# A routed mixture of experts on one core: order of ScalarE's and VectorE's work in the expert loop, ring lengths, turn of the sum loads, one wait

## What was changed

Four things. On ScalarE, `e_high(q + 2)` now stands ahead of the sigmoid of pair q; on VectorE, `e_gated(q)` stands ahead of `e_low(q + 2)`. The payload ring grows from 16 to 20 pairs, and `ys` from 24 to 28 tiles. A sum of the first pass is loaded behind the payload of three pairs later, where it was ten; the rows that pad the second pass are written at every other pair; and the adds of the second pass begin 7 pairs late, where it was 9, and catch up by four adds in three pairs, where it was two in one. In the routing, the last step's choice of experts waits for one step's scattered rows fewer.

```diff
--- before.py
+++ after.py
@@ -1430,7 +1430,7 @@
 
             def choose_experts(s, u):
                 link = pick_c.link
-                wait(dve, row_out, 16 * TILES * s)
+                wait(dve, row_out, 16 * TILES * min(s, STEPS - 2))
                 rank(s8m[:, :, :], EXPERTS, gt8, ge8, rt.lt8, cnt8)
                 wait(dve, rank_done, s)
                 for k in range(NSLOT):
@@ -1640,8 +1640,8 @@
     NT = ROUTED // 128 + EXPERTS - 1
     PAIRS = NT // 2
     NP, NALL = NSLOT * PAIRS, NSLOT * NT
-    RING, YS, RL, SEMS = 16, 24, 24, 4
-    AFTER, HELD = 10, 9
+    RING, YS, RL, SEMS = 20, 28, 24, 4
+    AFTER, HELD = 10, 7
     PL = 2 * RING
     GROUP = 4
     assert NT % GROUP == 0
@@ -1705,15 +1705,18 @@
                 sp.dma_start(pay[bass.ds(row, 128), :], T["pads"][128 * e:128 * e + 128, :]).then_inc(pad_in, 16)
                 sp.dma_start(sofar[bass.ds(row, 128), :], T["pads"][128 * e:128 * e + 128, 0:D]).then_inc(pad_in, 16)
 
+            sums = 0
             for q in range(NP + AFTER):
-                if RING <= q < RING + EXPERTS:
-                    second_pads(q - RING)
                 if q == PAIRS:
                     sp.wait_ge(pad_in, 32 * EXPERTS)
                 if q < NP:
                     load(q)
-                if q >= AFTER:
-                    load_sum(q - AFTER)
+                while sums < max(min(q - 2, PAIRS), q - AFTER + 1):
+                    load_sum(sums)
+                    sums += 1
+                if 16 <= q < 16 + 2 * EXPERTS and q % 2 == 0:
+                    second_pads((q - 16) // 2)
+            assert sums == NP
 
         @block.tensor
         def _(pe):
@@ -1805,10 +1808,11 @@
                     m = EM + 2 * (q % 2)
                     act.activation(ep[:, q % 2, :, :, :].rearrange("p t k c -> p t (k c)"), pm[:, m:m + 2, 0:192],
                                    ACT.Copy).then_inc(h1_done, 1)
+                if q + 2 < NP:
+                    e_high(q + 2)
+                if q < NP:
                     act.wait_ge(xg_done, q + 1)
                     act.activation(es[:, q % 2, :, :], ep[:, q % 2, :, 0, :], ACT.Sigmoid, scale=ALPHA).then_inc(sg_done, 1)
-                if q + 2 < NP:
-                    e_high(q + 2)
                 if 1 <= q <= NP:
                     act.wait_ge(gt_done, q)
                     wait(act, y_done, q - 2)
@@ -1884,16 +1888,16 @@
                     e_sum, 1)
 
 
-            turn = lambda q: q + 3 if q < PAIRS else max(q + 3, PAIRS + HELD + (q - PAIRS) // 2)
+            turn = lambda q: q + 3 if q < PAIRS else max(q + 3, PAIRS + HELD + 3 * (q - PAIRS) // 4)
             e_low(0)
             e_low(1)
             for q in range(NP + 3):
                 if q < NP:
                     e_product(q)
+                    e_gated(q)
                     if q + 2 < NP:
                         e_low(q + 2)
-                    e_gated(q)
-                for k in range(max(q - HELD, 0), q):
+                for k in range(max(q - HELD, 0), min(q, NP)):
                     if turn(k) == q:
                         e_add(k)
```

## The computation

```python
def swiglu(h):
    xg = jnp.minimum(h[..., ::2], LIMIT)
    xl = jnp.clip(h[..., 1::2], -LIMIT, LIMIT)
    return xg * jax.nn.sigmoid(ALPHA * xg) * (xl + 1.0)

def expert_ffn(x, W1, B1, W3, B3, W2, B2):
    h1 = jnp.einsum('td,edh->teh', x, W1) + B1
    h3 = jnp.einsum('td,edh->teh', x, W3) + B3
    g = swiglu(h1 * h3)
    return jnp.einsum('tei,eid->ted', g, W2) + B2
...
routed = jnp.einsum('ted,te->td', per_expert, combine)   # combine: weights of the 2 chosen experts
out = routed + shared_ffn(xt, ...)
```

## Baseline

| what | value |
|---|---|
| time, median of 3 runs | 1790.28 us (1788.51 to 1791.78) |
| the profiled execution: its own time, its span | 1786.43 us, 1784.6 us |
| busy: PE, PEld, DVE, ACT, POOL | 92%, 88%, 72%, 52%, 37% |
| share of the 16 DMA engines, 1580 to 1600 us | 0.70, at 207 GB/s |
| granted TensorE clock, 1560 to 1680 us | 1.00 |
| first product and last addition of the expert stage (DVE) | 1481.59 us, 1773.3 us |

### One profiled run, no edit

One profiled execution on the slowest core, in us unless ns is written; L12 is line 12 of the kernel. 1 busy time (PEld: TensorE's weight loads), 2 busy tenths in 40 slices (PEclk: granted clock), 3 DMA queues, 4 the chain that ended last, 5 costly groups with the idle time before them and its releaser, 6 DMA issues. The chain is left out here.

```text
span 1784.6 us, 36261 instructions
## 1 busy us (share of the span) xinstructions
PE 1640.5 (92%) x11974; PEld 1573.2 (88%) x11974; DVE 1277.5 (72%) x3850; ACT 934.1 (52%) x1912; POOL 657.6 (37%) x733
## 2 busy tenths in 40 slices
PE   8999899999999999999999999999998618899896
PEld 6999899989999999999999999999998517788785
DVE  7777466767777777777777777777777736677775
ACT  2445445555655555555565555555554405456464
POOL 1444121323443323343323344332334342454555
PEclk9999999999999999999999999999999759999998
DMA  7974322253223223323223322322323235664572
GB/s 276 301 237 156 89 48 54 75 173 92 74 79 82 69 66 89 84 73 85 77 61 81 92 76 78 84 71 63 89 77 114 90 101 171 190 202 143 174 219 77
DMA packets 225630, 202.13 MB, mean 113 GB/s; under 512 B 93438, under 2 KB 209720, under 8 KB 225032
## 3 DMA queue, kind: packets, MB, share of 16 engines
q1 hardware_dynamic: 196200, 149.12, 30.2%
q0 software_dynamic: 17232, 40.12, 6.2%
q10 hardware_dynamic: 12016, 10.59, 1.8%
HBM read 116.60 MB, written 80.45 MB: 110 GB/s over the span
## 5 line engine op out<-in xcount | busy, mean ns | idle before, releaser
L1039 ACT ACTIVATE qk<-fr 128x384 f32<-128x384 f32 x276 | 135.4, 492 | 145.4 <-PE fr L831 138.5
L1205 POOL DMA_INDIRECT m_pay<-pz,idx x138 | 136.8, 992 | 144.2 <-issue 137.2
L1184 POOL TENSOR_TENSOR rstd<-ve,mhalf 128x3 f32<-128x3 f32 x46 | 41.3, 897 | 391.6 <-DVE ve L115 391.6
L883 PE MATMUL bk<-wo,o_hi 96*128 96x384 f32 x483 | 142.8, 359 | 0.0
L509 PE MATMUL acc<-wk,xb 128*128 128x194 f32 x784 | 140.0, 332 | 2.5 <-DMA xb<-in_xw 2.3
L870 PEld LDWEIGHTS bk<-bd,v 128*96 128x96 f32 x1104 | 130.0, 165 | 11.4 <-DVE bd L1306 6.4
L870 PE MATMUL bk<-bd,v 128*96 128x128 f32 x1104 | 134.0, 276 | 6.1 <-DVE bd L1306 6.1
L925 PE MATMUL bk<-lin,hT 128*128 128x192 f32 x828 | 138.4, 326 | 0.8 <-ACT hT L1043 0.8
L925 PEld LDWEIGHTS bk<-lin,hT 128*128 128x128 f32 x828 | 135.2, 190 | 1.1 <-ACT hT L1043 1.1
L1522 DVE SCALAR_TENSOR_TENSOR logit<-lg,pos 32x256 f32<-32x256 f32 x276 | 115.6, 419 | 25.0 <-PE lg L902 11.6
L509 PEld LDWEIGHTS acc<-wk,xb 128*128 128x128 f32 x784 | 127.8, 190 | 3.2 <-DMA xb<-in_xw 2.6
(11 more groups left out here) (322 smaller groups left out, 4961.4 us busy)
## 6 DMA issues: line engine op xcount, KB each, us to landing
xb<-in_xw SPq DMA_DIRECT2D x49, 512.0 KB, 4.9
m_pl<-m_pay SPq DMA_DIRECT2D x152, 130.0 KB, 2.1
rel_d<-relp SPq DMA_DIRECT2D x69, 252.0 KB
m_rl<-m_sofar SPq DMA_DIRECT2D x152, 96.0 KB
qk<-qk SPq DMA_DIRECT2D x276, 48.0 KB
pos<-rel_d SPq DMA_DIRECT2D x69, 128.0 KB, 4.6
h<-hs SPq DMA_DIRECT2D x23, 288.0 KB, 3.8
hres<-hs SPq DMA_DIRECT2D x23, 288.0 KB, 3.2
```

Source lines behind the costliest of these rows:

```text
L883: m = pe.matmul(bank[:, 0:2 * D], o_hi[:, t, hd, :], wo[:, hd, :], start=False, stop=(hd == HEADS - 1))
L1039: act.activation(out, inp, func, **kw).then_inc(front_free, 1)
L1205: pool.indirect_dma_start(pay[:, :], bass.IndirectOffsetOnAxis(ap=idx[:, t, slot:slot + 1], axis=0), pz[:, u, t, :], None).then_inc(scat, 16)
```

## Forecast, written ahead of the run

The prediction took TensorE to become the expert stage's limit at 3.04 us a pair. Savings of 38 + 6 + 4 = 48 us from 1790.3 us gave 1742 us, between 1730 and 1764 us.

## Timing with the edit

The edit saved 2.3% of the run time.

| | before | after |
|---|---|---|
| time, median of 4 runs | 1791.03 us (1788.51 to 1793.18) | 1750.11 us (1747.64 to 1751.34) |
| span of the profiled execution | 1784.6 us | 1748.5 us |

The ratio is 0.977, with a 95% interval of 0.9753 to 0.9787. That is 40.9 us less, where 48 us were forecast; 1750 us lies inside the range of 1730 to 1764 us. The two profiled executions differ by only 36.1 us, largely because the unchanged routing steps of the one after, from the second on, happened to run 3.65 us later.

What follows compares the result with a forecast made beforehand.

Steps and rivals of the forecast that it cites:

- The period: Expert stage: a pair falls from 3.62 us to 3.05 to 3.15 us, VectorE losing 0.82 us idle, TensorE limiting at 3.04.
- Both reorderings break this chain: Expert stage: the high part needs only the earlier transpose, and the gate no longer waits for the split; VectorE about 2.80 us.
- The 38 us for 76 pairs: Expert stage: the shorter period saves 0.5 us on each of 76 pairs, 38 us in all.
- payload still leads by over ten pairs: SyncE's loads in both passes: payload's lead of over ten pairs was the reason to hold the slower end unlikely.
- The way to a slower end: SyncE, in order, blocks on an early sum's free slot ahead of payload, ending at 1800 us; chance of slower 0.04.
- Late payload: Expert stage: DMA share rises from 0.70 to 0.82, and late payload or sums could lengthen the period, giving back part.
- The 6 us for loads, rings and catch-up: Expert stage: earlier sums, longer rings and gentler catch-up save 6 us, mostly from 9.9 us of waits of VectorE's adds.
- The 4 us in the routing: Last routing step: the choice idles 7.27 us for scattered rows; only the ranking between is hidden, about 4 us.

## Review

### Why the prediction came out inside its range, and what it missed

**The period, right.** It was said that the high part (ScalarE's rounding of the transposed payload), made after the sigmoid, leaves VectorE idle 0.82 us in each pair of tiles, that reordering takes this away, that TensorE then limits at 3.04 us and a pair takes 3.05 to 3.15 us. The median period went from 3.62 to 3.08 us, against 3.04 by the sum, which rests on the wait of the weight load (0.58 us). In stretches without a stall TensorE is busy throughout (20.00 of 20 us from 1500 to 1520). With both orders undone in the changed kernel the period was 3.62 us again and the time 1775.1 us. The main cause of the gain is therefore the order of the work on ScalarE and VectorE: 1775.1 - 1750.1 = 25 us of the 41, and 27 us when made alone.

**"Both reorderings break this chain" left open that one is enough.** With ScalarE's order undone the kernel took 1753.3 us, with VectorE's undone 1748.3 us, against 1750.1 with both. VectorE has to find the high part ready when it comes to the split (the remainder that it makes of the same payload), and it does so whether the high part is made earlier or the split comes later.

**The 38 us for 76 pairs: right for the period, not reached as time.** 75 periods of 3.62 - 3.08 = 0.54 us are 40.5 us, but made alone the reorderings shortened the kernel by 27 us. The rest was lost to longer stalls: pairs 5 to 35 then took 17.5 us more than full periods, where it was 7.4 us before (116.0 - 30 x 3.62), and pairs 45 to 58 took 11 us more, where it was 7.4 (54.5 - 13 x 3.62). In the first stretch VectorE's adds waited for sums that SyncE had issued late; the second stretch was not taken apart.

**The step that failed: "payload still leads by over ten pairs".** Payload is the rows of tokens that SyncE loads for a pair. No row was given for this lead, and a ring of 20 pairs only allows a lead; SyncE has to win it. From the issue of a pair's payload to its transpose on TensorE passed at most 30.2 us in the kernel before (pair 45, counted from 0), about eight of its pairs. After the change it was at most 9.6 us in the first twenty pairs, three pairs. SyncE now loads the sums of one pair (the rows that the experts' results are added to) with each payload from pair 3 on, and issuing payload and sums of one pair takes it 2.86 us, against TensorE's 3.08, so the lead hardly grows. From pair 16 on the rows that pad the second pass are written between the loads, about 4.0 us a pair, and from pair 21 on TensorE waits for payload, six times, each time for one issued right behind pad writes. Pairs 5 to 35 took 104.5 us where 30 x 3.08 = 92.4 were possible. With the sixteen pad writes issued by GpSimd the same pairs took 92.7 us and the kernel 1737.8 us, 12.3 us less.

**The way to a slower end came in another form.** The fear was that SyncE, in order, blocks on the free slot of an early sum. SyncE did hold payload back, but by the time that it takes to issue: its waits in the expert stage after are 1.7 us in all, none of them for an add, which frees a slot of the sums' ring. It cost 12 us in the first pass (the 38 pairs of first choices), and not the 58 us between the forecast and the 1800 us that were named.

**Late payload was named, but with DMA as its cause, and it was not that.** The share of the DMA engines was to rise to 0.82; it was 0.76 from 1500 to 1520 us, without stalls, and 0.64 from 1540 to 1580 us, where TensorE stalled. The Trainium skill says, in "DMA: Bandwidth & Descriptors", section "Issuing engines are not separate DMA queues", that transfers issued by several engines share the same 16 DMA engines and that issuing from more engines saves only the sequencer's time, "which is usually small relative to the DMA itself". The first half fits the traces: while GpSimd issued the pads, from 1472 to 1486 us, the mean share of the 16 engines was 0.83, against 0.57 in the same window with SyncE alone issuing. As to the second, in this kernel the sequencer's time was the limit of the first pass, and taking sixteen issues from it was worth 12.3 us.

**The 6 us for loads, rings and catch-up came out with the other sign.** The forecast counted stalls that the earlier loads would take away. At 3.62 us a pair they did: with the orders undone, the expert stage took 274.1 us in place of 285.0. At 3.08 us other stalls took their place. Before, 285.0 - 75 x 3.62 = 13.5 us of the stage were no full periods; after, 247.7 - 75 x 3.08 = 16.7 us, so the stalls grew by 3 us instead of shrinking by 6. Beside the 12 us of the first pass, pairs 45 to 58, around the start of the second pass, took 45.6 us, 5.6 over 13 x 3.08. VectorE's adds waited 4.1 us there for sums of the second pass, and VectorE, catching up with the held adds, was busy 18.5 of the 20 us from 1640 to 1660. What each of these is worth was not tried.

**The 4 us in the routing, right.** From the indices of the last step but one to those of the last it took 18.64 us before and also with the reorderings alone, and 14.20 to 14.25 us in the five kernels that have the changed wait: 4.4 us, the ranking that now runs while the rows land. The kernel with this wait alone undone was not timed.

The terms then are 40.5 us of shorter periods, less 3.2 us of added stalls, which is the 285.0 - 247.7 = 37.3 us of the expert stage, and 4.4 us in the routing: 41.7 us, and 40.9 us were timed. That 1750 us lies inside the range is in part luck: the loss of 12 us behind SyncE stood in no term, and the width of the range took it in.

### What to carry to other kernels

When a change shortens the period of a pipeline, hold the new period against the issue time of every queue that feeds it, with the register loads between the issues: with the same loads and pads in SyncE's queue, the payload's lead lasted at 3.62 us a pair and ran out at 3.08. A ring's length is not a lead; read from the trace how long before its use each load is issued. And where two reorderings cut one chain, ask what each does alone.

### What the runs showed of the hardware

In this kernel a queue of plain loads was limited by its issuer while the DMA engines were at 0.64: two issues took 0.85 us on SyncE, the gap with a load of four row numbers into registers 1.61 us against 0.24 us without, and a row number with the two pad writes of one expert added about 2.3 us to two pairs (8.03 against 5.72 us). GpSimd took 1.72 us for the same row number and two writes (one expert's issues at 1474.32, the next one's at 1476.04 us).
